# A graph-attention layer on one core: scores and attention products of two tiles at a time in 64x64 parts of the array

### What is the reference?

```python
nx = layernorm(x, ln1_g, ln1_b)
q, k, v = (nx @ W + b  for q, k, v)          # 8 heads of 64
scores = einsum('bqhd,bkhd->bhqk', q, k) / sqrt(64)
scores = where(adj[:, None], scores, -1e9)   # 64 x 64 per graph and head
out = einsum('bhqk,bkhd->bqhd', softmax(scores), v) @ Wo + bo
x = x + out
return x + gelu(layernorm(x, ln2_g, ln2_b) @ W1 + b1) @ W2 + b2
```

### Which lines change?

Scores and attention products are computed for two tiles (a pair) at a time. Each matmul is now 64 rows by 64 columns of the array: for the scores the row half is the head's parity and the column half the graph, for the attention products the row half is the graph (the keys) and the column half the head's parity. Consecutive matmuls alternate between the row halves, and the two row halves write to different PSUM banks. `kT` and `probT` no longer hold zeros, and POOL no longer clears them. The softmax works on a pair: one operation of 1024 columns in place of two of 512, and one buffer for a pair in place of two slots. `att_hi` and `att_lo` work on a pair as well, out of two neighbouring `lin` banks. `ORDER`, `LAST_ORDER` and the lists of the engines are rewritten for pairs. At the start ACT makes group 0's high part (`nx_hi(0, k)` behind each `affine(0, k)`) in place of DVE.

```diff
-ORDER = [("S", 0), ("S", 1), ("U", 0), ("U", 1), ("U", 2), ("U", 3), ("P", 0), ("U", 4), ("P", 1), ("U", 5),
-         ("S", 2), ("S", 3), ("O", 0), ("O", 1), ("U", 6), ("U", 7), ("W", 0), ("U", 8), ("W", 1), ("P", 2),
-         ("U", 9), ("P", 3), ("U", 10), ("O", 2), ("O", 3), ("U", 11), ("W", 2), ("W", 3)]
+ORDER = [("S", 0), ("U", 0), ("U", 1), ("U", 2), ("U", 3), ("P", 0), ("U", 4), ("U", 5),
+         ("S", 1), ("O", 0), ("U", 6), ("U", 7), ("W", 0), ("U", 8), ("W", 1), ("P", 1),
+         ("U", 9), ("O", 1), ("U", 10), ("U", 11), ("W", 2), ("W", 3)]
...
-LAST_ORDER = [("S", 0), ("L", 2), ("S", 1), ("L", 5), ("P", 0), ("S", 2), ("L", 8), ("O", 0), ("P", 1), ("S", 3),
-              ("L", 11), ("O", 1), ("W", 0), ("P", 2), ("W", 1), ("O", 2), ("P", 3), ("M", 0), ("M", 1),
-              ("W", 2), ("M", 2), ("M", 3), ("O", 3), ("F", 0), ("W", 3)]
+LAST_ORDER = [("S", 0), ("L", 2), ("S", 1), ("L", 5), ("L", 8), ("P", 0), ("L", 11), ("O", 0), ("W", 0), ("P", 1),
+              ("W", 1), ("M", 0), ("M", 1), ("O", 1), ("M", 2), ("M", 3), ("F", 0), ("W", 2), ("W", 3)]
...
+            def score(g, par, u):
...
+                for t in range(2):
+                    for m in range(KC):
+                        for a in range(2):
+                            at = (2 * u + t) * P + a * NODES
+                            for h in range(2):
+                                rows = slice(h * HD, (h + 1) * HD)
+                                mm = pe.matmul(ps_scores[a * NODES:(a + 1) * NODES, h * KC + m, t, :],
+                                               qT[par][rows, m, at:at + NODES], kT[par][rows, m, at:at + NODES],
+                                               start=True, stop=True)
...
+            def prob_transposes(g, u):
...
+                for h in range(HEADS):
+                    mm = pe.transpose(ps_probT[:, h, :], prob[:, h, :, :], ident[:, :])
...
+            def attend(g, par, u, banks):
...
+                for t in range(2):
+                    for m in range(KC):
+                        out = (t * KC + m) * NODES
+                        for h in range(2):
+                            rows, head = slice(h * HD, (h + 1) * HD), 2 * m + h
+                            for a in range(2):
+                                keys = slice(a * NODES, (a + 1) * NODES)
+                                mm = pe.matmul(banks[a][rows, out:out + NODES],
+                                               v[par][keys, 2 * u + t, head * HD:(head + 1) * HD],
+                                               probT[keys, t, h * KC + m, :], start=True, stop=True)
...
+            def take_probT(g, u):
...
+                for t in range(2):
                     for a in range(2):
+                        act.activation(probT[a * NODES:(a + 1) * NODES, t],
+                                       ps_probT[t * NODES:(t + 1) * NODES, :, a * NODES:(a + 1) * NODES],
                                        ACT.Copy).then_inc(probT_done, 1)
...
             for k in range(KC):
                 affine(0, k)
+                nx_hi(0, k)
             weight_hi(1)
...
-                if is_first(g):
-                    dve.wait_ge(nx_done, KC * g + k + 1)
-                    dve.tensor_copy(nxT_hi[:, k], z1T[:, k]).then_inc(nx_hi_done, 1)
```

More of the change, by code:

```diff
@@ L95, in order_of @@
         return LAST_ORDER
-    late = LATE_UNITS if isinstance(g, int) and g == NG - 2 else []
-    return [(k, n) for k, n in ORDER if k in kinds_of(g) and not (k == "U" and n in late)]
+    if isinstance(g, int) and g == NG - 2:
+        order = [(k, n) for k, n in ORDER if not (k == "U" and n in LATE_UNITS)]
+        at = order.index(("O", 1))
+        order[at], order[at + 1] = order[at + 1], order[at]
+        return order
+    return [(k, n) for k, n in ORDER if k in kinds_of(g)]
 def units_through(g, j):
@@ L108, in lin_uses @@
 def lin_uses(g):
-    return [(g, k, n) for k, n in order_of(g) if k in "UTOWL"]
+    return [(g, k, j) for k, n in order_of(g) if k in "UTOWL" for j in ((2 * n, 2 * n + 1) if k == "O" else (n,))]
 def ring_place(g, kind, n):
@@ L535, in take_k @@
                 act.wait_ge(u_done, units_through(g, 3 * m + 1))
-                for h in range(2):
-                    rows = slice(h * HD, (h + 1) * HD)
-                    act.activation(kT[par][rows, :, m, :, h, :],
-                                   lin[bank][rows, :].rearrange("p (t a n) -> p t a n", a=2, n=NODES), ACT.Identity,
-                                   bias=cols[rows, 3, m:m + 1]).then_inc(k_done, 1)
-            def exponent(g, t):
-                act.wait_ge(shifted, TILES * g + t + 1)
-                wait(act, prob_done, TILES * g + t - 1)
-                act.activation(expd[:, t % 2], scores[:, t % 2], ACT.Exp, scale=SCALE).then_inc(exp_done, 1)
@@ L547, in take_probT, with exponent @@
-            def take_probT(g, t):
-                act.wait_ge(pt_done, TILES * g + t + 1)
-                wait(act, o_done, TILES * g + t - 1)
-                for h in range(2):
+                act.activation(kT[par][:, m, :], lin[bank][:, :], ACT.Identity,
+                               bias=cols[:, 3, m:m + 1]).then_inc(k_done, 1)
+            def exponent(g, u):
+                act.wait_ge(shifted, PAIRS * g + u + 1)
+                wait(act, prob_done, PAIRS * g + u)
+                act.activation(expd, scores, ACT.Exp, scale=SCALE).then_inc(exp_done, 1)
@@ L568, in unit @@
                         take(g + 1, 1 - par, j // 3, bank_of(g, "U", j))
+                unit(0)
                 exponent(g, 0)
-                unit(0)
-                exponent(g, 1)
                 unit(1)
@@ L996, in take_bank @@
                     elif kind == "U":
-                        per = 2 if n % 3 == 1 else 1
-                        pe.wait_ge(which, per * (KC * (i + 1) + n // 3 + 1))
+                        pe.wait_ge(which, KC * (i + 1) + n // 3 + 1)
                     elif kind == "T":
                         pe.wait_ge(which, KC * (i + 2) + n + 1)
+                    elif kind == "O":
+                        pe.wait_ge(which, PAIRS * i + n // 2 + 1)
                     else:
@@ L1028, in unit @@
                 mm.then_inc(u_done, 1)
-            def score(g, par, t):
-                n = TILES * g + t
-                if t == 0:
+            def score(g, par, u):
+                n = PAIRS * g + u
+                if u == 0:
                     pe.wait_ge(q_done, KC * (g + 1))
-                    pe.wait_ge(k_done, 2 * KC * (g + 1))
-                wait(pe, masked, n - 1)
-                for m in range(KC):
-                    for a in range(2):
-                        mm = pe.matmul(ps_scores[a * NODES:(a + 1) * NODES, t % 2, 2 * m:2 * m + 2, :],
-                                       qT[par][:, m, t * P + a * NODES:t * P + (a + 1) * NODES],
-                                       kT[par][:, t, m, a, :, :], start=True, stop=True)
+                    pe.wait_ge(k_done, KC * (g + 1))
+                wait_apart(pe, masked, n, s_passed)
+                for t in range(2):
[7 more added lines that the diff above has]
+                                               start=True, stop=True)
```

214 lines of the change are left out of this document (91 added, 123 removed).

### What did one profiled run look like?

The page is one execution under the profiler, slowest core; times in us unless marked ns, Lnnn a source line. Parts: engine busy times, 40 slices in busy tenths (PEclk is TensorE's granted clock), DMA queues, the critical chain, the costliest instruction groups (busy, mean ns, idle before and its releaser), DMA issues.

```text
span 2303.7 us, 30605 instructions
## 1 busy us (share of the span) xinstructions
PE 2266.8 (98%) x11568; PEld 1870.2 (81%) x11568; DVE 1198.4 (52%) x1975; ACT 785.0 (34%) x1298; POOL 289.9 (13%) x253
## 2 busy tenths in 40 slices
PE   6999999999999999999999999999999999999999
PEld 4888888888888887888888888888888888878887
DVE  5777777777777757434334334334334334334331
ACT  3444444444444444332222223232223232222232
POOL 3111121111111113610110110110110110100100
PEclk8999999999999999999999999999999999999999
DMA  4112211111111113211011011011011010010000
GB/s 138 47 58 67 80 55 55 55 55 55 55 61 63 42 53 131 87 37 37 1 38 37 1 38 37 1 38 37 1 38 37 1 38 32 5 38 19 19 19 19
DMA packets 67313, 99.29 MB, mean 43 GB/s; under 512 B 17680, under 2 KB 21776, under 8 KB 67216
## 3 DMA queue, kind: packets, MB, share of 16 engines
q1 hardware_dynamic: 61696, 97.27, 12.5%
q10 hardware_dynamic: 5520, 0.55, 0.2%
HBM read 64.25 MB, written 33.55 MB: 42 GB/s over the span
## 4 chain that ended last, share of the span: by engine, by line
PE 96%; DVE 2%; issue 1%; DMA 1%; ACT 0%; POOL 0%; SPq 0%; ACTq 0%; DVEq 0%
PE lin L154 10%; PE ps_out L154 10%; PE ps_out L156 10%; PE ps_out L155 10%; PE ps_h L154 10%; PE ps_h L156 10%; PE ps_h L155 10%; PE lin L156 10%; PE lin L155 10%; PE ps_scores L1040 2%; PE lin L1062 2%; PE ps_probT L1050 1%; DVE nxT_hi L746 1%; DMA raw<-in_L_gnn_W 0%; DMA x<-in_x 0%
## 5 line engine op out<-in xcount | busy, mean ns | idle before, releaser
L926 DVE TENSOR_TENSOR hT_lo<-hT,hT_hi 128x512 fp32r<-128x512 f32 x256 | 181.3, 708 | 856.9 <-ACT hT_hi L648 856.9
L638 ACT ACTIVATE hT<-ps_h,b_cols 128x512 f32<-128x512 f32 x256 | 176.6, 690 | 978.9 <-PE ps_h L156 978.9
L154 PE MATMUL ps_h<-mlp_nxT_hi,w_lo 128*128 128x512 f32 x1024 | 399.5, 390 | 5.1 <-issue 4.6
L154 PE MATMUL ps_out<-w_hi,hT_lo 128*128 128x512 f32 x1024 | 398.4, 389 | 0.5 <-POOL w_lo L453 0.5
L156 PE MATMUL ps_h<-mlp_nxT_hi,w_hi 128*128 128x512 f32 x1024 | 398.4, 389 | 0.0
L155 PE MATMUL ps_h<-mlp_nxT_lo,w_hi 128*128 128x512 f32 x1024 | 398.4, 389 | 0.0
L156 PE MATMUL ps_out<-w_hi,hT_hi 128*128 128x512 f32 x1024 | 398.4, 389 | 0.0
L155 PE MATMUL ps_out<-w_lo,hT_hi 128*128 128x512 f32 x1024 | 398.3, 389 | 0.0
L154 PEld LDWEIGHTS ps_h<-mlp_nxT_hi,w_lo 128*128 128x128 f32 x1024 | 192.3, 188 | 48.8 <-issue 8.2
L154 PEld LDWEIGHTS ps_out<-w_hi,hT_lo 128*128 128x128 f32 x1024 | 192.2, 188 | 40.7 <-issue 0.9
L156 PEld LDWEIGHTS ps_out<-w_hi,hT_hi 128*128 128x128 f32 x1024 | 192.4, 188 | 39.8
(11 more groups left out here) (90 smaller groups left out, 3207.5 us busy)
## 6 DMA issues: line engine op xcount, KB each, us to landing
xres<-in_x SPq DMA_DIRECT2D x64, 256.0 KB, 2.9
x_scratch<-xres SPq DMA_DIRECT2D x64, 256.0 KB, 2.0
x<-x_scratch SPq DMA_DIRECT2D x16, 1024.0 KB, 5.5
out<-x SPq DMA_DIRECT2D x64, 256.0 KB, 2.3
x<-in_x SPq DMA_DIRECT2D x15, 1024.0 KB, 5.8
raw<-in_L_gnn_W SPq DMA_DIRECT2D x16, 512.0 KB, 3.6
x<-in_x SPq DMA_DIRECT2D x4, 256.0 KB, 4.1
qT<-in_L_gnn_Wq SPq DMA_DIRECT2D x1, 1024.0 KB, 7.8
```

The source lines that it names most:

```text
L154: pe.matmul(out, lhs[1], rhs[0], start=first, stop=False)
L638: act.activation(hT[:, m % 2], ps_h[m % 2][:, :], ACT.Gelu, bias=b1_cols[:, m:m + 1]).then_inc(gelu_done, 1)
L926: dve.tensor_tensor(hT_lo[:, m % HR], hT[:, m % 2], hT_hi[:, m % HR].bitcast(F32), ALU.subtract).then_inc(h_split, 1)
```

### How long did it take before?

| | |
|---|---|
| median of three runs | 2305.48 us (2303.38 to 2309.60) |
| profiled execution | 2305.49 us, its span 2303.70 us |
| TensorE matmuls busy | 2266.8 us, 98% of the span |
| TensorE weight loads busy | 1870.2 us, 81% |
| DVE, ACT, POOL busy | 1198.4, 785.0, 289.9 us (52%, 34%, 13%) |
| attention half, MLP half | about 900 us and 1400 us |
| scores, attention products, transposes of probabilities (busy) | 63.4, 62.8 and 38.4 us |

### What was predicted before the run?

TensorE's own work, busy 98% of the span, was taken as the bound. From 2305.49 us, groups (44.2, 2.5, 6.0) and start (9.7) took 62.4 off, waits added 1.5 and 3.9: net 57.0, 2248.5 us, range 2238 to 2300.

### Did it help?

Change in run time: -2.5%.

The changed kernel takes **2246.91 us** (median of 4 runs, 2246.27 to 2248.51) where the kernel before takes 2305.48 in the same comparison (median of three; a fourth run of it, at 3268.28, is left out): a ratio of **0.9745, 95% interval 0.9732 to 0.9757**. Forecast were 2248.5 us, from 2238 to 2300. The profiled execution has a span of 2244.5 us, where that of before had 2303.70, 59.2 less.

A forecast was written before the change was run, and what follows sets the result against it.

The forecast's parts named there:

- Smaller parts: Score and attention stretches: four parts side by side, 14 ns a record, 4.05 us a group for 7.45, 3.4 less.
- "floor" rival: Rival, chance 0.10: score and attention records have a least spacing between 14 and 28 ns; at 21, 2276 us.
- overhead rule: Objection for score and attention records: some 60 cycles overhead per matmul, 25 ns a record, kernel near 2292 us.
- Weight loads: Rival, chance 0.10: in score and attention stretches a part's record waits for its own 137 ns load; 2329 us.
- late DVE: Rival, chance 0.08: DVE's pair softmax makes projection 0 wait; 15 us per further microsecond a group, at one 2264 us.
- The wait for probT: Before each group's second attention products, behind four ACT copies: 0 to 0.27 us, taken as 0.1, 1.5 in all.
- The start: Before group 0: cast on ACT, clears dropped, fourth chunk's product at 19.94 in place of 29.64, 9.7 us earlier.
- the clock's earlier rise: At the start: with less idle ahead, full clock may come earlier, worth up to 1.9 us; nothing taken.
- "3.9 us more": Attention loop, grown to 928 matmul records: an instruction wait of 0.77 us at each of its 5 returns.
- The tail: Groups 14 and 15: whole chain halved in steps, 3.0 us off each, between 0 and 3.4, despite fewer units.
- "own range": Whole kernel: 2238 with earlier clock and no added waits; 2265 with 18 ns spacing, 2 us per return, no tail gain.

The follow-up runs named there:

- e1: Changed kernel with the same score and attention products reordered so that row halves no longer alternate; 2332.9 us, ratio 1.0115 against the kernel before.
- e2: Changed kernel with every score product cut into two of 32 moving columns, attention products left as they are; 2294.18 us, ratio 0.9951 against the kernel before.
- e5: Kernel before with only group 0's high-part cast moved from DVE to ACT, POOL's clears kept; 2297.34 us, ratio 0.9955 against the kernel before.
- e3: Changed kernel with 64 increments of an unread semaphore ahead of TensorE's first wait; 2260.28 us, ratio 0.9796 against the kernel before.
- e4: Changed kernel with 160 unread semaphore increments ahead of TensorE's first wait; 2281.22 us, ratio 0.9889 against the kernel before, 13.8 us of it the start.
- e8: Kernel before with 64 unread semaphore increments ahead of TensorE's first wait; 2297.41 us, ratio 0.9959 against the kernel before without them.
- e10: Changed kernel with 320 unread semaphore increments ahead of TensorE's first wait; read for its loops, no total given: 8.8 us of instruction waits, 5 times.
- e7: Changed kernel with another order of work in its last two groups on TensorE, DVE and ACT; 2237.1 us, ratio 0.9697 against the kernel before.

### Why was the prediction right, and where it was not?

- **Smaller parts.** Right: 4.33 us a group where 4.05 was forecast, 14.7 ns a record where 14 was. Of the reason given, that the moving size and the number of parts set the spacing, e1 shows what it left out: the parts work together only if the program alternates between them. The "floor" rival exists as well, at 15 ns over the four parts instead of 21, which is 58 ns a part (e2); it lies so close to the array's work that it cost 0.3 us a group. By the overhead rule of the Trainium skill that the prediction weighed (TensorEngine Tiling (Array Packing), Instruction Overhead) a record would take 25 ns, as estimated there; the trace does not agree.
- **Weight loads, late DVE.** Neither came as described. The load is 134 ns long and a part starts a record every 59 ns (4 x 14.7), so two loads of a part are under way at once; that the loads set this 59 ns is not excluded (e2). In the loop no projection waits for the low part.
- **The wait for probT.** 0 in place of 1.5 us: the copies took 595 ns, the lower row.
- **The start.** 11.1 in place of 9.7: the fourth chunk came 9.2 us sooner, the cast's place was the cause (e5), and the clock's earlier rise, which the forecast priced at up to 1.9 us and took as 0, came too: 1.9 us more up to the first scores. The granted clock was 0.50 from 29.64 to 34.50 before; after, the slow products end near 21 us.
- **"3.9 us more" at the loop's returns.** This step failed. It took the number of instructions in a loop for the cause. The attention loop did get 928 records, and pays 0.6 us in all (654.62 - 13 x 50.31); the MLP's waits went from 4.6 us to none with the same 768. What the step left out is where the loop lies within packets of 256 instructions (e3, e4, e8 to e10), which no row of before could tell. At another place the changed kernel would have come out at 2260 us. Length counts beside it: the loop of e2, with 2 x 592 records, waits 12.8 us, though it lies as in the changed kernel (its program ahead of the loop is longer by 128 records with their loads, 256 instructions, and its first return waits 84 records behind, at 168 again).
- **The tail.** "3.0 us off each" failed: 1.0 off and 1.9 on. The step said that the whole chain is halved in steps. The number of handovers is halved, but each operation is nearly twice as long (the masked copy 1318 ns in place of 736), and in groups 14 and 15 there are fewer units to hide the pair's chain. The prediction named the spot (projection 0 of the last group "waits longer") and gave it no price; it is 4.2 us, with the half-speed products behind it. e7 shows that the order did it, not a lack of work alone.
- That the sum came out this close is luck: the misses nearly cancel: tail +6.9 and longer stretches +2.5 (13 x 0.19), against returns and MLP -8.7, probT -1.5 and start -1.4, together -2.2. The ends of the forecast's "own range", 2238 and 2265, do not follow from the terms named with them: those give some 2241 and 2275.

### What carries over to other kernels?

When small matmuls are cut so that several parts of the array can work at once, write the program so that neighbouring records go to different parts, and stop cutting when the spacing of records no longer falls. Doubling the size of a chain's steps is free where there is other work to hide it; at the ends of a program, where there is not, the order has to be made anew. Before a gain of half a per cent is believed, or a loss explained, put some idle instructions ahead of the loops and time both kernels again.

### What did the runs show that was not expected?

- 64 instructions that do nothing made one kernel 12 us slower and the other 10 us faster, and the effect agrees with a period of 256 instructions (0 and 256 alike, 64 and 320 with the wait at the same record, 160 shifted as the count says). Which position within a packet is good, and why fewer packets went with longer waits, stays open.
- A DVE cast that starts beside POOL's work ends 0.3 us after POOL's last instruction: 4.75 us with one instruction there and 9.98 with the clears behind it, where 0.42 is its own time.
- In a stretch with one row half at a time, an attention record of the other half started six records early: TensorE does look past a busy part, but only a little.
- The least spacing of small records is one part's, 58 ns with 64 columns and with 32; records of different parts start 6 to 7 ns apart.
